# Moving the one-token decay of a chunked delta rule from odd queries to even keys

**Profiler page.** How to read it: one execution, slowest core, us unless ns; L and a number is a source line. 1 busy time by engine, 2 the same in 40 slices (tenths; PEclk the granted TensorE clock), 3 DMA queues, 4 the chain that set the end, 5 groups by cost and what they waited for, 6 DMA issues and landing times. The chain is left out here.

```text
span 4489.8 us, 180202 instructions
## 1 busy us (share of the span) xinstructions
PE 4143.9 (92%) x76786; PEld 2588.5 (58%) x76786; DVE 3306.1 (74%) x5648; ACT 2301.9 (51%) x5547; POOL 956.6 (21%) x1800
## 2 busy tenths in 40 slices
PE   8999999999999999999999999758788768999999
PEld 4666667676766667666766667623333334444443
DVE  4888888888888888888888888649999981122221
ACT  4566666666666666666666666444444331111110
POOL 1333232333333232333333332200000000000000
PEclk8999999999999999999999999878988888999999
DMA  2212122221212122212212121132333323000000
GB/s 73 67 53 68 58 68 58 65 63 58 72 49 75 56 65 61 67 56 65 66 56 73 48 74 55 51 118 76 84 100 85 84 66 151 0 29 28 0 19 10
DMA packets 133581, 277.34 MB, mean 62 GB/s; under 512 B 20860, under 2 KB 62352, under 8 KB 129328
## 3 DMA queue, kind: packets, MB, share of 16 engines
q1 hardware_dynamic: 132640, 265.61, 19.4%
q10 hardware_dynamic: 144, 0.20, 0.0%
HBM read 235.09 MB, written 30.67 MB: 59 GB/s over the span
## 5 line engine op out<-in xcount | busy, mean ns | idle before, releaser
L414 PE MATMUL a_pb<-a_x_t,a_w_qkv 128*128 128x512 f32 x1536 | 839.0, 638 | 14.8 <-DMA a_x_t<-in_x_t 7.4
L1278 DVE TENSOR_TENSOR a_nq<-a_nq,a_tot 128x512 f32<-128x512 f32 x768 | 509.6, 705 | 131.4 <-PE a_pb L436 90.5
L1254 DVE SCALAR_TENSOR_TENSOR a_acc<-a_pb,a_taps,a_acc 128x511 f32<-128x511 f32 (+2 forms) x576 | 425.2, 738 | 43.5 <-ACT a_acc L847 13.8
L1974 PE MATMUL m_p_y<-m_h,m_ident 128*128 128x512 f32 x512 | 285.6, 710 | 120.5 <-DVE m_h L2172 120.5
L436 PEld LDWEIGHTS a_pb<-a_nq,a_ks 128*32 128x32 f32 x20480 | 213.4, 111 | 188.0 <-issue 108.4
L2440 PE MATMUL f_pb<-f_x_t,f_w_gu 128*128 128x512 f32 x704 | 308.0, 592 | 0.0
L414 PEld LDWEIGHTS a_pb<-a_x_t,a_w_qkv 128*128 128x128 f32 x1536 | 240.0, 191 | 99.4 <-issue 68.6
L1646 POOL COPY a_apt<-a_apt_fine 32x256 f32<-32x256 f32 x256 | 101.1, 395 | 913.0 <-DVE a_apt_fine L1299 887.5
L2494 ACT ACTIVATE f_gate<-f_pb 128x512 f32<-128x512 f32 x132 | 78.8, 597 | 411.7 <-PE f_pb L2440 275.3
L2166 DVE TENSOR_TENSOR_SCAN m_h<-m_da,m_h 128x2048 f32<-128x2048 f32 x64 | 283.1, 4424 | 6.8 <-ACT m_da L2095 1.4
L436 PE MATMUL a_pb<-a_nq,a_ks 128*32 128x32 f32 x20480 | 251.3, 200 | 29.5 <-DVE a_nq L1415 15.6
(11 more groups left out here) (295 smaller groups left out, 9095.1 us busy)
## 6 DMA issues: line engine op xcount, KB each, us to landing
a_rows<-rows SPq DMA_DIRECT2D x192, 512.0 KB, 3.8
a_amp_sums<-amp_sums SPq DMA_DIRECT2D x64, 508.0 KB, 3.7
attn_o<-a_o_t SPq DMA_DIRECT2D x64, 256.0 KB, 2.5
m_b_rows<-ssm_bc SPq DMA_DIRECT2D x64, 256.0 KB, 3.6
m_c_rows<-ssm_bc SPq DMA_DIRECT2D x64, 256.0 KB, 4.6
m_o_t<-attn_o SPq DMA_DIRECT2D x16, 1024.0 KB, 8.7
a_w_qkv<-in_w_qkv SPq DMA_DIRECT2D x48, 256.0 KB, 2.8
f_w_gu<-in_w_gu SPq DMA_DIRECT2D x3, 1536.0 KB, 17.1
```

What stands on the lines that cost most here:

```text
L414: mm = nc.tensor.matmul(pb[:, V_BANK if i == P_V else KQ_BANK], w_qkv[:, i, k], x_t[:, k, b * T:(b + 1) * T], start=(k == 0), stop=(k == D ...
L1254: last = nc.vector.scalar_tensor_tensor(acc[:, i, d:T], src[:, 0:T - d], taps[:, i, 3 - d:4 - d], acc[:, i, d:T], ALU.mult, ALU.add)
L1278: last = nc.vector.tensor_tensor(part, part, spread(blocks, shape), ALU.mult)
L1974: nc.tensor.matmul(p_y[:, et], ident[:], h[:, (b * DS + n) % 3, et], start=(n == 0), stop=(n == DS - 1), skip_group_check=True).then_inc(s ...
```

**Old kernel.**

| | before |
|---|---|
| time, median of 3 runs | 4474.57 us (4468.83 to 4490.4) |
| the profiled execution: its span | 4489.8 us |
| TensorE (PE) busy | 4143.9 us, 92% |
| weight loads (PEld) busy | 2588.5 us, 58% |
| VectorE (DVE) busy | 3306.1 us, 74% |
| ScalarE (ACT) busy | 2301.9 us, 51% |
| GpSimd (POOL) busy | 956.6 us, 21% |
| mean granted TensorE clock | 0.962 of full speed |

**Reference program.**

```python
def step(S, inp):                       # S is 128 x 128 per head
    qt, kt, vt, bt, gt = inp            # gt: decay per key channel
    Sd = S * gt[..., None]
    v_pred = jnp.einsum('bhk,bhkv->bhv', kt, Sd)
    S_new = Sd + jnp.einsum('bhk,bhv->bhkv', kt * bt[..., None], vt - v_pred)
    ot = jnp.einsum('bhk,bhkv->bhv', qt, S_new)
    return (S_new, ot)
...
decay_fast = jnp.exp(g_chan[None, None] * amp_fast[..., None])
decay_slow = jnp.exp(g_chan[None, None] * amp_slow[..., None])
```

**Patch.**

- `prepare_nq` fills `nq` without the decay `e1`: its second multiply goes.
- `first_ks`, new, runs on the DVE between the decays of level 6 and `prepare_nq(QUERY)`. It writes the even keys of `ks` times the decay of the odd token beside them. ScalarE's `copy_ks` writes the odd keys alone.
- The product of level 0 waits for `first_ks` as well.
- Behind the product of level 0, the even tokens of `nq` are multiplied by `e1` and the odd tokens by the decay over two tokens, both rates and both kinds in one multiply each (1024 elements per partition). The decay of `ks` at this level is no longer there.
- At the last level, `nq` is decayed in chunks 1 to 3 and `ks` in chunks 0 to 2, in place of all four.
- ScalarE may write `e1` for the next unit once the queries of level 0 are decayed.

```diff
                     if level == 0:
                         pe.wait_ge(nq_ready, s.due(0, 1, 1))
                         pe.wait_ge(ks_ready, s.due(0, 1, 1))
+                        pe.wait_ge(ks_decayed, s.due(0, LEVELS, 1))
...
-                    nc.scalar.copy(ks[:, s.ring(1, 2)], spread(kq[:, s.ring(1, 4), NEG_K:NEG_K + 1], [P, 2, T])
-                                   ).then_inc(ks_ready, 1)
+                    odd = right(kq[:, s.ring(1, 4), NEG_K:NEG_K + 1], 1)
+                    nc.scalar.copy(right(ks[:, s.ring(1, 2)], 1), spread(odd, [P, 2, T // 2, 1])).then_inc(ks_ready, 1)
...
-                    need(act, ks_decayed, s.due(0, LEVELS, 1))
+                    need(act, nq_decayed, s.due(0, LEVELS, 1))
...
+                def first_ks(s):
+                    dve.wait_ge(e1_ready, s.due(1, 1, 1))
+                    dve.wait_ge(silued, s.due(1, 3, P_K + 1))
+                    need(dve, kt_sum, s.due(-1, TT - 1, TT - 1))
+                    even = left(kq[:, s.ring(1, 4), NEG_K:NEG_K + 1], 1)
+                    nc.vector.tensor_tensor(left(ks[:, s.ring(1, 2)], 1), spread(even, [P, 2, T // 2, 1]),
+                                            right(e1[:], 1), ALU.mult).then_inc(ks_decayed, 1)
+
                 def decay_nq(s, level):
...
                     if level == 0:
                         dve.wait_ge(tot_ready, s.due(0, 1, 1))
+                        first = left(nq[:, n2].rearrange("p r k t -> p (r k) t"), 1).rearrange(
+                            "p (r k) s h -> p r k (s h)", r=2)
+                        nc.vector.tensor_tensor(first, first, spread(left(e1[:], 1).rearrange(
+                            "p r s h -> p r (s h)").unsqueeze(2), [P, 2, 2, T // 2]), ALU.mult)
+                        then = right(nq[:, n2].rearrange("p r k t -> p (r k) t"), 1).rearrange(
+                            "p (r k) s h -> p r k (s h)", r=2)
+                        nc.vector.tensor_tensor(then, then, spread(tot[:, n2, sums_of(1)].rearrange(
+                            "p (r s) -> p r s", r=2).unsqueeze(2), [P, 2, 2, T // 2]), ALU.mult).then_inc(nq_decayed, 1)
+                        return
                     for rate in (SLOW, FAST):
                         part = right(nq[:, n2, rate], hs)
...
+                        if level == LEVELS - 1:
+                            part, blocks = part[:, :, 1:TT], blocks[:, :, 1:TT]
+                        last = nc.vector.tensor_tensor(part, part, spread(blocks, list(part.shape)), ALU.mult)
                     last.then_inc(nq_decayed, 1)
...
+                    part = left(ks[:, n2], hs)
+                    blocks = tot[:, n2, sums_of(level)].rearrange("p (r s two) -> p r s two", r=2, two=2)[:, :, :, 1:2]
+                    if level == LEVELS - 1:
+                        part, blocks = part[:, :, 0:TT - 1], blocks[:, :, 0:TT - 1]
+                    nc.vector.tensor_tensor(part, part, spread(blocks, list(part.shape)), ALU.mult).then_inc(ks_decayed, 1)
...
                     part = nq[:, s.ring(1, 2), :, kind]
-                    nc.vector.tensor_tensor(part, spread(kq[:, s.ring(1, 4), kind:kind + 1], [P, 2, T]),
-                                            rows[:, 2 * kind:2 * kind + 2], ALU.mult)
-                    dve.drain()
-                    dve.wait_ge(e1_ready, s.due(1, 1, 1))
-                    last = nc.vector.tensor_tensor(part, part, e1[:], ALU.mult)
+                    last = nc.vector.tensor_tensor(part, spread(kq[:, s.ring(1, 4), kind:kind + 1], [P, 2, T]),
+                                                   rows[:, 2 * kind:2 * kind + 2], ALU.mult)
...
                         decay_nq(late, 6)
+                    if late.has(1):
+                        first_ks(late)
                     if late.has(1):
                         prepare_nq(late, QUERY)
```

More of the change, by code:

```diff
@@ L1278, in decay_nq @@
-                        last = nc.vector.tensor_tensor(part, part, spread(blocks, shape), ALU.mult)
-                    last.then_inc(nq_decayed, 1)
[L1280 to L1285, removed]
@@ L1286, in decay_nq @@
-                    nc.vector.tensor_tensor(part, part, spread(blocks.rearrange("p (s two) -> p s two", two=2)[:, :, 1:2],
-                                                               [P, T // hs, hs]), ALU.mult).then_inc(ks_decayed, 1)
+                        blocks = tot[:, n2, sums_of(level, slice(rate, rate + 1))].rearrange(
+                            "p (s two) -> p s two", two=2)[:, :, 0:1].unsqueeze(1)
+                        if level == LEVELS - 1:
+                            part, blocks = part[:, :, 1:TT], blocks[:, :, 1:TT]
```

**Predicted.** TensorE was taken to bound the attention stage, 2708 of 2811 us. Of 29 us of waits that could go, about half would: -14 us, 4460 us; range 4437 (all waits gone and a little more) to 4478 us (no gain).

**After the run.** Change in run time: -0.8%.

| | before | after |
|---|---|---|
| time, median | 4473.78 us (4468.83 to 4490.4, 4 runs) | 4444.19 us (4425.89 to 4447.84, 4 runs) |
| ratio | 1 | 0.992, 95% interval 0.9896 to 0.9943 |
| span of the profiled execution | 4489.8 us | 4439.1 us |

A forecast was written before the change was run, and what follows sets the result against it.

The forecast's parts named there:

- TensorE bounds the attention stage: Attention stage, 2811 us for 64 units: TensorE's records fill 2708 us, the vector engine's only 2416.
- the query wait: First product waiting for the second query multiply: 10.6 us idle in 19 units, some 5 more under matmuls; would go.
- the wait for GpSimd's copies: TensorE's next wait, at L561, 13.5 us: expected to take back about what the query wait releases.
- the kernel would end slower, 4502 us: One-token level's multiplies reached no sooner, 2.5 us against 2.07: second level's product 0.43 us later per unit; slower 0.07.
- The vector work: Vector time per unit: 1.1 us less, some 0.4 more at the last level; about 1.5, 96 us, nearly all off the bound.
- The sum: TensorE's waits in the attention stage: of 29 us that could go, about half does, -14 us, 4460 us.

**Why the direction and the range held, and why the gain was twice the forecast.**

The forecast was 14 us less, 4460 us, and held it likeliest (0.62) that the time would stay within 0.5%. The kernel took 4444.19 us, 29.6 less, and by the interval of the ratio 0.6 to 1.0% less, which had a chance of 0.31. The range, 4437 to 4478 us, held.

**That TensorE bounds the attention stage and vector work counts only where TensorE waits for its result** held. With the second multiply of the negated keys put back, 1.23 us of vector work per unit, the kernel took 4444.44 us against 4444.19 for the change as it is.

**The main cause of the gain** is the vector engine's stretch between a growth step (it takes up TensorE's last sum of 32 x 32 blocks of the unit at work) and the last query multiply of the next unit. Two waits of TensorE hang on it: the first product, level 0, waits for the queries, and the product behind it for GpSimd's copies, which run beside this stretch's multiplies. Before, the stretch took 5.87 us, so that the first product began 6.11 us after TensorE had released the growth step; held by nothing, it begins after 6.10. That is a tie, and in the 23 of 61 units in which the vector engine began the growth step late, the product was late too, 10.9 us in sum. The copies then held the next product by some 0.25 us in nearly every unit, 15.5 us in sum. The change cuts the stretch to 4.94 us, and the queries lie ready a microsecond ahead. With the queries' second multiply alone put back, the stretch took 6.27 us and the kernel 4505.82. With the smallest part of the change alone, the last level's multiplies cut by a quarter, it took 4454.27 where the kernel before took 4477.51 beside it, because 0.41 us of this stretch was enough to free 18 of these 26 us.

**That the query wait would go, 10.6 us and some 5 hidden under matmuls,** was right in kind. The starts of matmuls give 75.3 us before and 64.4 after ahead of the first product, -11: what the row of waits showed, with no 5 us behind it.

**That the wait for GpSimd's copies would take back about what the first releases, since the growth step moves up by only a few tenths,** is the step that failed. That wait went altogether, from 13.5 us in one trace of before and 14.7 in a second one to none. The growth step did move up by little, 0.02 us in the middle unit and 0.2 on average, but the copies do not run at their own pace from there. They were slow because the vector engine multiplied beside them: a copy that overlaps such a multiply ends 0.25 us behind its end, 310 of 372 copies in the kernel before, and the last one of each unit, which runs beside none, takes 0.40 us. So the last copy ends 0.78 us behind the last query multiply before and after, and the copies came earlier with the queries instead of being met by them.

**That the kernel would end slower, 4502 us, if the vector engine came no sooner to the two longer multiplies of the one-token level, 2.5 us where 2.07 stood, and so late to the second level's product,** named a real cost. They took 2.64 us. With the change the vector engine comes to them 0.94 us sooner after the first product's start, so the second level's product was not late (70.9 us before, 70.1 after, from the sum ahead of it). Where it came to them no sooner, with the queries' second multiply put back, that product waited in 60 units, and the kernel took 4505.82 us, near the 4502 named for this case. In the changed kernel the cost showed later: the multiplies delay the vector engine's next work, and the transposes that wait for the recurrence's new state lost 7 us (42.6 to 49.8). With half of one multiply left out, the kernel took 4423.29 us, 21 us less, and that loss was gone (42.4). With the one-token level alone, without the shorter last level, these places lost more (60.3), and the time was 4456.4. The sum of the forecast had no term for it.

**The vector work** was added up as 1.1 us less per unit at and ahead of the one-token level; the prices named (two multiplies of 1.25 us less, two of 0.69 grown to 1.25) give 2.50 - 2 x 0.56 = 1.38, and with 0.4 at the last level 1.8 in place of 1.5. The vector engine's busy time fell by 1.4 us per unit, since the key multiply took 0.88 us where 0.69 was priced and one of the longer multiplies 1.41 where 1.25 was. No term of the time hung on this sum.

**The sum**, -14 us and 4460, was half of the measured -29.6. The terms by the traces, in sum -34: -26 us at and behind the first product where -14 was forecast, -1 at the second level's product and +7 at the transposes where nothing was, and some -14 of stalls inside runs of like matmuls, where TensorE waits for no other engine. That last term was not foreseen, and it is most of what the traces show beyond the forecast: for the prediction, luck. It is 52 and 59 us in two traces of before, 38 after and 29 to 43 in five variants. With the queries' second multiply put back it is 30.5, though the first product waits there again, so it does not follow from that wait. What TensorE waits for in these stalls is its own program, as the last section shows; why less of it comes late with the change stays open. Also open is how much the shorter work behind the product is worth: 21 us by the medians, while the two profiled executions lie 6.8 us apart, which the 7 us at the transposes account for.

**What to carry to other kernels.**

When two waits of the bound engine hang on one instruction of another engine, shortening that stretch pays for both: look at when each releaser ends against the same instruction, over several units, before letting one wait take back what the other gives. Moving work from ahead of a product to behind it is not free: follow the engine that does it to the next thing that the bound engine needs from it. And two parts that shorten the same stretch don't add: here the shorter last level brought 23 us alone and the change at the one-token level 21, both together some 30.

**What the runs showed of the hardware that was not expected.**

GpSimd's copies of 32 x 256 took 0.40 us alone, and as long beside a vector instruction that reads PSUM. A copy that overlapped a vector multiply with two SBUF inputs ended 0.25 us behind the end of that multiply, however long it ran: in 310 of 372 copies before, in 313 of 378 after, and in 371 of 372 with the queries' second multiply put back, where a sixth multiply stood in the row.

The stalls inside TensorE's runs of like matmuls, 0.2 to 2.0 us each, do not fall anywhere. Counted through TensorE's records, its matmuls, weight loads and waits, they stand whole multiples of 256 apart: 93 of 99 in the first trace of before and 52 of 56 after lie at the same two places of each 256. The page of before shows a DMA queue that moved 611 packets of 16 KB, one for every 256 of TensorE's 156442 records:

```profile
## 3 DMA queue, kind: packets, MB, share of 16 engines
...
q8 instruction: 611, 10.01, 1.0%
```

At these stalls the matmul started 1.2 to 1.6 us after the latest such packet had landed, in nearly all of them and in every kernel; where there was no stall the packet had mostly landed earlier, 2.5 us before in the middle. So TensorE waits there for the next 256 instructions of its own program, at 93 of 574 such places in the stage before and at 52 of 575 after. No run here shows why some packets come late.
